# Delta layer: level products in pairs of batches, TensorE's, ScalarE's and VectorE's orders within a turn rewritten, two filler products in level 1

## The chip, the cores and the metric

One Trainium2 chip; the kernel runs on one of its cores. The metric is the device time of one execution in microseconds (us); "the median" is that of three runs. TensorE is the matrix engine (PE in the rows), VectorE is DVE, ScalarE is ACT, GpSimd is POOL, and SP is the queue that issues the DMAs.

## The reference

Two decoder layers on x of shape (4, 256, 256), each with three sublayers and a layer norm behind each sum. Only the first sublayer, a gated delta rule, is touched by the change:

```python
mixed_qkv = silu(causal_depthwise_conv1d(x @ W_qkv, conv_w))      # 4 taps
query, key = l2norm(query), l2norm(key)                           # 16 heads of 128
...
attn = -(einsum('bhcid,bhcjd->bhcij', k_beta, key) * decay_mask)  # strictly lower
attn = fori_loop(1, chunk_size, correction_step, attn) + eye      # inverse of a unit triangular matrix
value_corrected = einsum('bhcij,bhcjd->bhcid', attn, v_beta)
def chunk_step(last_st, c): ...                                   # state carried from chunk to chunk
normed = rmsnorm_gated(core, z, norm_w)
x = layernorm(x + normed @ W_out)
```

The other five sublayers (a quantised product, a mixture of 16 experts, linear attention, cross attention, a feed-forward layer) stand as they were.

## The kernel before

The delta layer (delta_layer) works in 16 turns, one for each key head with its two value heads; the loop of two turns runs seven times, and the last two turns are written out. A sequence of 256 rows is cut into two chunks of 128 (c = 0, 1), so a turn holds four batches (b) x two value heads (h) x two chunks = 16 units. Turn t solves its own units and at the same time makes the inputs of turn t + 1: "more" in the code is that there is a next turn. No scheduler sets an order. Each engine runs its own list, written by hand in its function turn, and semaphores join the lists.

For the next turn, TensorE projects q, k and two halves of v (project, L440), ScalarE copies each out of PSUM and scales the first tap (tap), VectorE adds three more taps (L922), ScalarE takes the silu and squares, and TensorE sums the squares (norms, L451). products then sums the decays by products of bfloat16 (L490 to L495; ScalarE's decays takes the exponential into E), multiplies keys with keys and queries for chunk 0 (L502) and chunk 1 (L507), and project_z the gates between them (L466). VectorE's coefficients turns the products into Bm (the triangular matrices, L956) and Im (L958).

The inverse of each unit's 128 x 128 triangular matrix begins with blocks of 16. SP's move_blocks writes the diagonal blocks of Bm to DRAM (L355) and reads them back with a block in each partition (L357); VectorE inverts them (invert_blocks, L967 to L991); SP writes the inverses (L360) and reads them into UTs[0], U_second and the diagonal of U (L364, L367, L372).

Three levels (16, 32, 64) then join blocks of twice the size. In each, TensorE's level makes a first product for each unit (into half a PSUM tile, L529, L531), VectorE's level copies or masks it into Xs (L1005, L1013, L1017), TensorE makes a second product with Xs (L540, L542), and the result is added or copied into U (VectorE L1024 and L1026; in level 1 ScalarE's extend_u, L763), with 32 x 32 transposes into the next level's UT (turn_u, L1046). A batch's two products share one PSUM bank. Of the output partitions, the first products of levels 0 and 1 and the second ones of levels 1 and 2 take the lower 64, level 2's first the upper 64, level 0's second all.

solve (L552 to L574) applies the inverses and the carried state, VectorE's normalise scales the result, and turn_out and project_out (L584, L594) project it back; add_out (L1090) adds it to x_res. TensorE's order in a turn before is:

```python
for ct in range(4): ... project(t + 1, ct)
level(t, 0); level(t, 1); norms(t + 1); level(t, 2)
solve(t, q, more); products(t + 1, 1 - q); project_z(t + 1, 3, 0, 1)
turn_out(t); project_out(t, 0, 1, 2); turn_v(t + 1, 0, 1, 2, 3); project_out(t, 3)
```

## Time and profile before

| | |
|---|---|
| median of 3 runs | 1970.52 us (1970.38 to 1976.68) |
| the profiled execution | 1975.4 us |
| its span, first to last instruction | 1973.6 us |
| mean granted TensorE clock | 0.956 |
| busy over the span | PE 93%, DVE 65%, ACT 51%, POOL 7% |
| stretch with 14 of the 16 turns | 69.4 us to 1045.1 us of the span |

A row of a timeline has the start in us from the span's start, the time from the first start to the last end of the merged instructions, engine, line, operation, out<-in, shapes and how many (x).
### The profile page before, as it was taken

How to read it: one execution, taken by the hardware profiler on the slowest of the kernel's cores; microseconds unless marked ns; L12 is line 12 of the kernel's file. 1: busy time of each engine (PE TensorE's matmuls, PEld its weight loads, DVE VectorE, ACT ScalarE, POOL GpSimd, SP SyncE). 2: the span in 40 equal slices, each digit the busy share in tenths (PEclk: the TensorE clock that was granted, in tenths of full speed). 3: DMA queues.
4: the chain of work that ended last, by engine and by line, in shares of the span. 5: the costliest groups of instructions: out<-in, count | busy, mean ns of one | idle time of the engine just before them, and what ended most of it. 6: DMA issues, size and time to landing. Idle time of an engine off the chain costs nothing. (4 is left out here: it accounts for less than half of the span.)

```text
span 1973.6 us, 29532 instructions
## 1 busy us (share of the span) xinstructions
PE 1834.4 (93%) x9972; PEld 1329.4 (67%) x9972; DVE 1281.2 (65%) x3325; ACT 1002.5 (51%) x2341; POOL 147.6 (7%) x125
## 2 busy tenths in 40 slices
PE   6899999999999999999999874899999999999897
PEld 3678768777776876877787662455555566776654
DVE  5788888788877878888888758422223544454535
ACT  5667776676666767667767441211111344444411
POOL 1011011101101101110110100100000000000000
PEclk8899999999999999999999886899999999999999
DMA  2101110110111011011011100032232000000010
GB/s 88 33 12 28 40 28 16 35 38 14 27 39 29 15 36 40 7 33 40 15 27 26 22 33 0 26 92 80 89 93 78 27 27 27 13 14 12 20 40 29
DMA packets 134867, 68.45 MB, mean 35 GB/s; under 512 B 108720, under 2 KB 117424, under 8 KB 134448
## 3 DMA queue, kind: packets, MB, share of 16 engines
q1 hardware_dynamic: 134704, 66.45, 13.2%
q8 instruction: 81, 1.33, 0.3%
q14 instruction: 82, 0.67, 0.1%
HBM read 59.01 MB, written 7.41 MB: 34 GB/s over the span
## 5 line engine op out<-in xcount | busy, mean ns | idle before, releaser
L440 PE MATMUL ps<-xT,w_in 128*128 128x512 f32 x512 | 227.3, 602 | 15.1 <-DMA w_in<-in_w_in 7.1
L440 PEld LDWEIGHTS ps<-xT,w_in 128*128 128x128 f32 x512 | 97.7, 193 | 135.1 <-issue 126.9
L1383 PE MATMUL ps<-xT,m_w 128*128 128x512 f32 x400 | 181.4, 596 | 1.1 <-PEq L108 1.1
L922 DVE SCALAR_TENSOR_TENSOR conv<-raw,conv_cur,conv 128x1020 f32<-128x1020 f32 (+2 forms) x96 | 121.8, 1283 | 46.4 <-ACT conv L699 44.1
L1420 ACT ACTIVATE m_sg<-ps 128x512 f32<-128x512 f32 x50 | 29.9, 597 | 220.7 <-PE ps L1383 220.7
L1463 DVE TENSOR_TENSOR m_mid<-ps,m_weight 128x512 f32<-128x512 f32 x44 | 30.4, 692 | 165.4 <-PE ps L1383 165.4
L922 DVE SCALAR_TENSOR_TENSOR vT<-raw,conv_cur,vT 128x1020 f32<-128x1020 f32 (+2 forms) x96 | 135.2, 1409 | 2.3
L1383 PEld LDWEIGHTS ps<-xT,m_w 128*128 128x128 f32 x400 | 76.5, 192 | 76.4 <-issue 73.9
L466 PE MATMUL ps<-w_z,xT 128*128 128x256 f32 x512 | 126.5, 380 | 0.0
L594 PE MATMUL ps<-w_out,E 128*128 128x256 f32 x512 | 115.9, 380 | 0.0
L466 PEld LDWEIGHTS ps<-w_z,xT 128*128 128x128 f32 x512 | 96.4, 191 | 19.6 <-issue 7.7
L1834 ACT ACTIVATE x_pT<-ps 128x512 f32<-128x512 f32 x64 | 38.2, 597 | 134.0 <-PE ps L1747 134.0
L594 PEld LDWEIGHTS ps<-w_out,E 128*128 128x128 f32 x512 | 95.2, 191 | 11.7
L696 ACT ACTIVATE raw<-ps 128x1024 f32<-128x1024 f32 x64 | 65.0, 1016 | 70.7 <-PE ps L440 36.9
L1391 PEld LDWEIGHTS ps<-m_w,m_hid 128*128 128x128 f32 x400 | 75.9, 190 | 31.4 <-issue 23.4
L1391 PE MATMUL ps<-m_w,m_hid 128*128 128x256 f32 x400 | 94.4, 379 | 0.0
L1046 DVE STREAM_TRANSPOSE UT<-U 32x128 f32<-32x128 f32 x256 | 76.7, 300 | 21.2 <-ACT U L763 18.6
L956 DVE SCALAR_TENSOR_TENSOR Bm<-ps,c_neg,E 128x128 f32<-128x128 f32 x256 | 77.4, 344 | 16.1 <-PE ps L507 11.7
L1869 DVE COPY x_oT<-ps 128x512 f32<-128x512 f32 x32 | 22.1, 692 | 97.0 <-PE ps L1757 97.0
L662 POOL TENSOR_TENSOR conv<-out_x,z_silu 128x256 f32<-128x256 f32 x64 | 59.1, 955 | 327.8 <-DVE out_x L1071 327.8
L1862 DVE CUSTOM_DVE_ANT_0 x_hidden<-ps,x_hide 128x256 f32<-128x256 f32 x128 | 48.9, 420 | 47.8 <-PE ps L1739 47.8
L1757 PE MATMUL ps<-x_pT,x_ctxN 128*128 128x256 f32 x256 | 71.3, 401 | 4.5 <-DVE x_res L1874 2.7
(291 smaller groups left out, 4007.6 us busy)
## 6 DMA issues: line engine op xcount, KB each, us to landing
m_w<-in_m_w SPq DMA_DIRECT2D x25, 384.0 KB, 3.3
w_in<-in_w_in SPq DMA_DIRECT2D x16, 512.0 KB, 4.6
m_weight<-m_comb_rows SPq DMA_DIRECT2D x20, 256.0 KB, 4.2
x_w<-in_x_w SPq DMA_DIRECT2D x8, 640.0 KB, 3.8
w_z<-in_w_in SPq DMA_DIRECT2D x16, 256.0 KB, 3.2
w_out<-in_w_out SPq DMA_DIRECT2D x16, 256.0 KB, 2.9
d_blocks_out<-blk_uu SPq DMA_DIRECT2D x16, 256.0 KB, 2.9
f_raw<-in_f_w SPq DMA_DIRECT2D x8, 384.0 KB, 3.0
```

The costliest lines, as they stand in the source:

```text
L440: done = pe.matmul(ps[:, 2 * (ct % 2) + h, :], w_in[:, c, ct * P:(ct + 1) * P], k.xT[:, c, h * 512:(h + 1) * 512], start=c == 0, stop=c == ...
L466: done = pe.matmul(ps[:, tile // 2, (tile % 2) * D:(tile % 2 + 1) * D], k.xT[:, c, tile * P:(tile + 1) * P], w_z[:, c, :], start=c == 0, s ...
L594: done = pe.matmul(ps[:, 4 + b, c * D:(c + 1) * D], osT[:, h, tile * P:(tile + 1) * P], w_out[:, h, :], start=h == 0, stop=h == GQA - 1)
L662: pool.tensor_tensor(os[:, 2 * b + 1, :, :], out_x[:, b, :, :], zs[q][:, 2 * b + 1, :, :], ALU.mult)\
L696: act.activation(raw[:, ct, :], region(ct % 2), ACT.Copy).then_inc(raw_done, 1)
L922: ins = dve.scalar_tensor_tensor(to, src, conv_cur[:, w:w + 1], to, ALU.mult, ALU.add)
L956: dve.scalar_tensor_tensor(Bm[:, unit(b, h, c), :], part(b, 0), c_neg[q][:, 2 * b + c, h:h + 1], E[:, b, h, c, :], ALU.mult, ALU.mult)
L1046: done = dve.transpose(UTs[n + 1][col:col + w, own_u, to:to + w], U[row:row + w, own_u, col:col + w])
L1383: done = pe.matmul(ps[:, 4 + 2 * half + m, :], w_gu[q][:, m, c, :], k.xT[:, c, half * HALF:(half + 1) * HALF], start=c == 0, stop=c == KT - 1)
L1391: done = pe.matmul(ps[:, tile // 2, (tile % 2) * D:(tile % 2 + 1) * D], hid[:, half, j * P:(j + 1) * P], w_down[q], start=isinstance(n, in ...
L1757: done = pe.matmul(ps[:, 4 + b % 2, h * S:(h + 1) * S], ctxN[:, 2 * b + j, :], pT[:, n % 2, j, :], start=j == 0, stop=j == 1)
L1862: done = dve.tensor_tensor_reduce(out=hidden[:, n % 2, c, :], in0=ps[:, n % 2, c * S:(c + 1) * S], in1=hide[:, n // GQA, :], scale=1.0, sc ...
```

## The change

Units are numbered so that the batches of a pair (0 and 1, 2 and 3) can be worked on together (unit, side). The level products of a pair alternate between the lower and the upper 64 output partitions of one bank, and first and second products have banks of their own; level 0's second product joins a pair's two units in one block-diagonal product of 128 rows; level 2 uses 64 of the 128 rows. SP loads U_second in eight DMAs instead of four. The decay sums leave products: they are written to banks 0 to 3 (sum_decays) between the levels, and ScalarE takes their exponentials there, ahead of solve. A half of project 2 and all of project 3 move between level 0's products. keep_busy puts a product of 512 columns and one of 256 into level 1. ScalarE copies raw earlier and takes the silu of v's first half before copy_out; VectorE's order spreads the second convolution's and v's taps, and scales, over the levels and solve, and writes chunk 1's Im behind the last Bm.

```diff
+KEEP_FIRST = (4 * P, 2 * P)
...
-            return b * UC + h * 2 + c
+            return (b % 2 * (B // 2) + b // 2) * UC + h * 2 + c
...
+        def side(b):
+            return slice(b % 2 * (P // 2), (b % 2 + 1) * (P // 2))
...
-                sp.wait_ge(bi_ready, t * B + B)
+                sp.wait_ge(bm_ready, t * B + B)
...
                 for r in range(1, BLK, 2):
-                    sp.dma_start(U_second[half(r), :, half(r)], blocks_out[r, :, 0].rearrange("u j i -> j u i"))\
-                        .then_inc(u_loaded, 16)
+                    for w in range(2):
+                        at = slice(w * (P // 2) + half(r).start, w * (P // 2) + half(r).stop)
+                        sp.dma_start(U_second[at, :, :, at].rearrange("p v i n -> p (v i) n"),
+                                     blocks_out[r, w * (NU // 2):(w + 1) * (NU // 2), 0].rearrange("u j i -> j u i"))\
+                            .then_inc(second_loaded, 16)
...
-            def project(t, ct):
-                if ct >= 2:
+            def project(t, ct, chunks=range(KT)):
+                if ct >= 2 and 0 in chunks:
                     pe.wait_ge(raw_done, t * 4 + ct - 1)
...
-                done.then_inc(proj_ready, 1)
+                if KT - 1 in chunks:
+                    done.then_inc(proj_ready, 1)
...
+            def sum_decays(t, q, *batches):
+                pe.wait_ge(cur_ready, t + 1)
+                for b in batches:
+                    pe.wait_ge(raw_done, t * 4 + 3 + b // 2)
+                    if b == 0:
+                        pe.wait_ge(sse_ready, t + 1)
+                    pe.matmul(ps[:, b, :], id_bf, neg_bf.unsqueeze(1).to_broadcast([P, UC, P]), start=True, stop=False)
...
             def products(t, q, peeled=False):
-                pe.wait_ge(c_ready, t + 1)
                 at = t * B + 1
...
-                project_z(t, B, peeled=peeled)
-                for b in range(B):
-                    pe.wait_ge(decay_ready, at + b)
                     pe.matmul(bank(b), kq[q][:, 2 * b, 0, :], kq[q][:, 2 * b:2 * b + 2, :, :], start=True, stop=True)\
                         .then_inc(kk0_ready, 1)
+                project_z(t, B, peeled=peeled)
                 for b in range(B):
...
-                for b in range(B):
+                for pair in range(B // 2):
                     if n == 0:
-                        pe.wait_ge(x_added, t * B + b + 1)
+                        pe.wait_ge(x_added, t * B + 2 * pair + 2)
                     else:
-                        pe.wait_ge(ut_done, at_ut + b)
+                        pe.wait_ge(ut_done, at_ut + 2 * pair + 2)
+                    if n == LV - 1:
+                        pe.sem_inc(x_seen, 1)
                     for i in range(UC):
-                        u = b * UC + i
-                        if n < LV - 1:
-                            done = pe.matmul(half_tile(b, i)[top], B_second[n][:, u, :], UTs[n][:, u, :], start=True, stop=True)
-                        else:
-                            done = pe.matmul(half_tile(b, i)[low], Bm[:, u, low], UTs[n][:, u, :], start=True, stop=True)
+                        for b in (2 * pair, 2 * pair + 1):
+                            u = unit(b, 0, 0) + i
+                            if n < LV - 1:
+                                done = pe.matmul(half_tile(2 * pair, i)[side(b)], B_second[n][:, u, :], UTs[n][:, u, :],
+                                                 start=True, stop=True)
+                            else:
+                                done = pe.matmul(half_tile(2 * pair, i)[side(b + 1)], Bm[top, u, low], UTs[n][top, u, :],
+                                                 start=True, stop=True)
                     done.then_inc(x_ready, 1)
+                    if n == 1:
+                        keep_busy(bank(2 * pair + 1), KEEP_FIRST[pair])
+            def keep_busy(at, n):
+                pe.matmul(at[:, 0:n], k.c(C_ID), k.xT[:, 0, 0:n], start=True, stop=True)
...
+            def times_second(t, n):
...
+                at = t * XS_OF_TURN + XS_BEFORE[n]
...
+                    pe.wait_ge(second_loaded, t * (16 * BLK) + 16 * BLK)
+                for pair in range(B // 2):
+                    pe.wait_ge(xs_ready, at + (pair + 1 if n == 0 else 2 * pair + 2))
...
                     for i in range(UC):
-                        u = b * UC + i
                         if n == 0:
-                            done = pe.matmul(half_tile(b, i), Xs[n][:, u, :], U_second[:, u, :], start=True, stop=True)
-                        else:
-                            done = pe.matmul(half_tile(b, i)[top], Xs[n][:, u, :], halves(U[:, u, :], n, 1), start=True, stop=True)
-                    done.then_inc(y_ready, 1)
+                            done = pe.matmul(bank(2 * pair + 1).rearrange("p (w u n) -> p w u n", w=2, u=UC)[:, :, i, :],
+                                             Xs[n][:, pair, i, :], U_second[:, pair, i, :], start=True, stop=True)
+                            continue
+                        for b in (2 * pair, 2 * pair + 1):
...
-                        pe.wait_ge(raw_done, t * 4 + 8)
...
+                        pe.wait_ge(decay_ready, (t + 1) * B + B)
...
                 project_z(0, 3, 0, 1)
                 turn_v(0, 0, 1, 2, 3)
             def turn(t, q, more):
                 if more:
                     pe.wait_ge(w_loaded, t * 16 + 32)
-                    for ct in range(4):
-                        if ct < 2:
-                            pe.wait_ge(v_ready, t * 4 + 2 * ct + 2)
+                    for ct in range(2):
+                        pe.wait_ge(v_ready, t * 4 + 2 * ct + 2)
                         project(t + 1, ct)
-                level(t, 0)
-                level(t, 1)
+                    project(t + 1, 2, (0,))
+                times_first(t, 0)
+                if more:
+                    project(t + 1, 2, (1,))
+                times_second(t, 0)
+                if more:
+                    project(t + 1, 3)
+                times_first(t, 1)
+                times_second(t, 1)
                 if more:
                     norms(t + 1)
-                level(t, 2)
+                    sum_decays(t + 1, 1 - q, 1)
+                times_first(t, 2)
+                if more:
+                    sum_decays(t + 1, 1 - q, 2)
+                times_second(t, 2)
+                if more:
+                    sum_decays(t + 1, 1 - q, 3, 0)
                 solve(t, q, more)
...
+                for n, b in enumerate((1, 2, 3, 0)):
+                    act.wait_ge(decay_sum, t * B + n + 1)
+                    act.activation(E[:, b, :, :, :].rearrange("p h c n -> p (h c n)"), ps[:, b, :], ACT.Exp).then_inc(decay_ready, 1)
...
+            def take_cross(t):
...
                 n, o = t + 1, 1 - q
                 if more:
                     act.wait_ge(conv_cur_ready, n + 1)
-                    for ct in range(3):
+                    for ct in range(2):
+                        raw_copy(n, ct)
                         tap(n, ct)
                     silu(n, o, 0)
                     square(n, o, 1)
+                    raw_copy(n, 2)
+                    tap(n, 2)
                     silu(n, o, 1)
                     square(n, o, 0)
+                extend_ut(t)
+                if more:
+                    raw_copy(n, 3)
+                extend_u(t)
+                if more:
+                    act.activation(warm[:], k.const[:, C_ONE:C_ONE + 1], ACT.Exp)
+                if more:
+                    decays(n, o)
+                solve(t, q)
+                if more:
+                    take_cross(n)
                     tap(n, 3)
-                    act.activation(warm[:], k.const[:, C_ONE:C_ONE + 1], ACT.Exp)
-                extend_u(t)
-                solve(t, q)
-                if more:
-                    decays(n, o)
                     root_k(n)
                 squares(t, 0, *range(EARLY, B))
                 squares(t, 1, *range(B))
                 root_out(t)
+                if more:
+                    silu(n, o, 2)
                 copy_out(t)
                 if more:
-                    silu(n, o, 2)
                     gate_z(n, o)
                     silu(n, o, 3)
...
+                        if c:
+                            done.then_inc(bm_ready, 1)
+                        else:
+                            intra(b, c).then_inc(bi0_ready, 1)
+                for b in range(B):
+                    intra(b, 1)
...
+                if n == 0:
+                    dve.wait_ge(u_loaded, t * (16 * BLK) + 16 * BLK)
+                    for pair in range(B // 2):
+                        dve.wait_ge(y_ready, at + 2 * pair + 1)
+                        u = U[:].rearrange("p (w v u) (q z s) -> p v w (u q) z s", w=2, v=B // 2, z=2, s=s)[:, pair, :, :, 1, :]
+                        dve.tensor_tensor(u, u, bank(2 * pair + 1).rearrange("p (w n s) -> p w n s", w=2, s=s), ALU.add)\
+                            .then_inc(u_ready, 2)
+                        for b in (2 * pair, 2 * pair + 1):
+                            turn_u(t, n, b)
...
                 if more:
-                    scales(t + 1, 1 - q)
+                    tap(t + 1, 2, 2)
+                    tap(t + 1, 2, 3)
...
                     taps(n, 0)
+                take_x(t, 0)
+                if more:
                     taps(n, 1)
-                for m in range(LV):
-                    level(t, m)
+                take_y(t, 0)
+                take_x(t, 1)
+                take_y(t, 1)
+                if more:
+                    scales(n, o)
+                take_x(t, 2)
+                take_y(t, 2)
+                if more:
+                    tap(n, 2, 1)
                 solve(t, q, more)
                 if more:
-                    taps(n, 2)
                     coefficients(n, o)
```

TensorE, from the last project to level 0's second product, before; out_x and rhs hold the packed second blocks of Bm, and each row of 8 is two batches:

```order
L440 MATMUL ps<-xT,w_in 128x512 x4
L518 ISA
L520 ISA
L523 REGISTER_ALU
L529 MATMUL ps<-UT,out_x 64x64 x8
L523 REGISTER_ALU
L529 MATMUL ps<-UT,out_x 64x64 x8
L534 ISA
L536 ISA
L540 MATMUL ps<-U_second,Xs 128x64 x4
```

The same place in the change:

```order
L451 MATMUL ps<-xT,w_in 128x512 x2
L535 ISA
L537 ISA
L549 MATMUL ps<-UT,out_x 64x64 x16
L451 MATMUL ps<-xT,w_in 128x512 x2
L568 ISA
L570 ISA
L575 MATMUL ps<-U_second,Xs 128x2x64 x4
L570 REGISTER_ALU
L575 MATMUL ps<-U_second,Xs 128x2x64 x4
L448 REGISTER_ALU
L451 MATMUL ps<-xT,w_in 128x512 x4
```

Half of project 2 now stands between level 0's two products and project 3 behind them, and the second product is eight instructions of twice the columns.

TensorE, from level 1's second product to level 2's first, before:

```order
L542 MATMUL ps<-U,Xs 64x64 x4
L446 REGISTER_ALU
L447 REGISTER_ALU
L451 MATMUL ps<-const,vn 128x2 x8
L525 REGISTER_ALU
L531 MATMUL ps<-UT,Bm 64x64 x4
```

And in the change (L463 is norms, L502 to L507 the decay sum of one batch):

```order
L581 MATMUL ps<-U,Xs 64x64 x8
L458 REGISTER_ALU
L459 REGISTER_ALU
L463 MATMUL ps<-const,vn 128x2 x8
L502 MATMUL ps<-consts_bf 128x512
L504 MATMUL ps<-rows,pick_cur 128x256 x2
L507 MATMUL ps<-pick_cur,rows 128x2x128 x2
L542 REGISTER_ALU
L552 MATMUL ps<-UT,Bm 64x64 x8
```

A decay sum, which stood in products behind solve, is now between norms and level 2, and a row of level products is a pair of batches.

VectorE, from the end of solve to the first coefficients, before:

```order
L1071 TENSOR_TENSOR out_x<-out_x,ps 128x256 x4
L916 REGISTER_ALU
L922 SCALAR_TENSOR_TENSOR vT<-raw,conv_cur,vT 128x4x255
L70 REGISTER_ALU
L922 SCALAR_TENSOR_TENSOR vT<-raw,conv_cur,vT 128x4x254
L70 REGISTER_ALU
L922 SCALAR_TENSOR_TENSOR vT<-raw,conv_cur,vT 128x4x253
L956 SCALAR_TENSOR_TENSOR Bm<-ps,c_neg,E 128x128 x2
L958 TENSOR_TENSOR Im<-ps,E 128x256
```

And in the change, to the last of Im:

```order
L1001 SCALAR_TENSOR_TENSOR vT<-raw,conv_cur,vT 128x4x254
L71 REGISTER_ALU
L1001 SCALAR_TENSOR_TENSOR vT<-raw,conv_cur,vT 128x4x253
L1165 TENSOR_TENSOR out_x<-out_x,ps 128x256 x4
L1028 REGISTER_ALU
L1038 SCALAR_TENSOR_TENSOR Bm<-ps,c_neg,E 128x128 x2
L1029 TENSOR_TENSOR Im<-ps,E 128x256
...
L1038 SCALAR_TENSOR_TENSOR Bm<-ps,c_neg,E 128x128 x8
L1029 TENSOR_TENSOR Im<-ps,E 128x256 x4
```

The taps of v's first half stand ahead of solve's last sums, the coefficients follow these at once, and chunk 1's eight Bm come before its four Im.

## Rows read from the trace of the kernel before

**Rows 1.** The page: busy us of each engine, share of the span, instructions.
```profile
PE 1834.4 (93%) x9972; PEld 1329.4 (67%) x9972; DVE 1281.2 (65%) x3325; ACT 1002.5 (51%) x2341; POOL 147.6 (7%) x125
```

**Rows 2.** Table by stretches: us, busy us (instructions) of each engine, granted clock, DMA share.
```profile
69.40:1045.10 975.70, 953.46 (x6330) 743.87 (x6329) 791.09 (x2019) 686.29 (x1600) 123.75 (x97) 0.97 0.13 28
437.80:441.20 3.40, 3.40 (x34) 3.40 (x34) 3.17 (x12) 2.83 (x4) 1.50 (x1) 0.50 0.03 7
```

**Rows 3.** Groups by line, 69.4 to 1045.1: count, busy us, mean ns, idle before.
```profile
L440 PE MATMUL ps<-xT,w_in 128*128 128x512 f32 x448 | 197.2, 598 | 8.0 <-issue 5.2 <-ACT v L733 2.7
```

**Rows 4.** TensorE's waits, same stretch: us in total, times, longest.
```profile
PE ps L479 <- ACT vT L708: 10.1, 14, 0.7
```

**Rows 5.** Timeline of TensorE in one turn.
```profile
417.83 13.90 PE L440 MATMUL ps<-xT,w_in 128*128 128x512 f32 x32
...
433.93 3.78 PE L540 MATMUL ps<-U_second,Xs 64*128 64x64 f32 x32 [0.20 <-DVE Xs L1005]
437.65 3.55 PE L529 MATMUL ps<-UT,rhs 128*64 128x64 f32 x32
...
443.07 1.95 PE L451 MATMUL ps<-const,vn 128*128 128x2 f32 x16
444.95 1.90 PE L531 MATMUL ps<-UT,Bm 128*64 128x64 f32 x29
...
448.64 2.05 PE L552 MATMUL ps<-v,U 128*128 128x128 f32 x16
...
459.34 0.38 PE L490 MATMUL ps<-consts_bf 128*128 128x512 bf16 x1
...
461.98 1.03 PE L466 MATMUL ps<-w_z,xT 128*128 128x256 f32 x4
```

**Rows 6.** Timeline of TensorE where level 2's groups meet.
```profile
446.74 0.22 PE L542 MATMUL ps<-U,Xs 128*64 128x64 f32 x1
446.74 0.22 PE L531 MATMUL ps<-UT,Bm 128*64 128x64 f32 x1
446.80 0.22 PE L542 MATMUL ps<-U,Xs 128*64 128x64 f32 x1
446.80 0.22 PE L531 MATMUL ps<-UT,Bm 128*64 128x64 f32 x1
446.86 1.86 PE L542 MATMUL ps<-U,Xs 128*64 128x64 f32 x29
```

**Rows 7.** Timeline of SP's DMA issues in the same turn.
```profile
404.56 3.75 SPq L355 DMA_DIRECT2D d_blocks_in<-Bm  x8
411.26 0.34 SPq L357 DMA_DIRECT2D blk<-d_blocks_in  x1
420.96 0.34 SPq L360 DMA_DIRECT2D d_blocks_out<-blk_uu  x1
...
425.70 1.92 SPq L367 DMA_DIRECT2D U_second<-d_blocks_out  x4
427.67 3.88 SPq L372 DMA_DIRECT2D U<-d_blocks_out  x8
```

**Rows 8.** DMA issues, 399 to 440: count, KB each, median us to landing.
```profile
U<-d_blocks_out SPq DMA_DIRECT2D x8, 16.0 KB, 1.9
```

**Rows 9.** Timeline of VectorE in the same turn.
```profile
402.29 0.61 DVE L956 SCALAR_TENSOR_TENSOR Bm<-ps,c_neg,E 128x128 f32<-128x128 f32 x2 [0.35 <-PE ps L507]
...
413.36 0.18 DVE L967 COPY blk_uu<-blk 128x8 f32<-128x8 f32 x1 [1.86 <-DMA blk<-d_blocks_in]
...
420.55 0.38 DVE L991 COPY blk_uu<-blk_uu 128x256 f32<-128x256 f32 x1
420.84 2.48 DVE L1090 TENSOR_TENSOR x_res<-x_res,ps 128x512 f32<-128x512 f32 x4
...
438.26 1.25 DVE L1046 STREAM_TRANSPOSE UT<-U 32x128 f32<-32x128 f32 x4
439.55 2.42 DVE L1013 COPY Xs<-ps 32x128 f32<-32x128 f32 x8
```

More of the change, by code:

```diff
@@ L239, in delta_layer @@
         U, UTs = sb("U", [P, NU, P]), [sb(f"UT{s}", [P, NU, P // 2]) for s in OUTER]
-        U_second = sb("U_second", [P // 2, NU, P // 2])
-        Xs = [sb("Xs0", [P // 2, NU, P])] + [sb(f"Xs{s}", [P, NU, P // 2]) for s in OUTER[1:]]
+        U_second = sb("U_second", [P, B // 2, UC, P])
+        Xs = [sb("Xs0", [P, B // 2, UC, P])] + [sb(f"Xs{s}", [P, NU, P // 2]) for s in OUTER[1:]]
         vn0, vn0s, rhs1, out_x = (sb(n, [P, B, GQA, P]) for n in ("vn0", "vn0s", "rhs1", "out_x"))
@@ new lines, in times_second @@
+                            continue
+                        for b in (2 * pair, 2 * pair + 1):
+                            u = unit(b, 0, 0) + i
+                            if n < LV - 1:
+                                done = pe.matmul(half_tile(2 * pair + 1, i)[side(b)], Xs[n][:, u, :], halves(U[:, u, :], n, 1),
+                                                 start=True, stop=True)
+                            else:
+                                done = pe.matmul(half_tile(2 * pair + 1, i)[side(b)], Xs[n][low, u, :], U[low, u, low],
+                                                 start=True, stop=True)
+                            if i == UC - 1:
+                                done.then_inc(y_ready, 1)
@@ L545, in solve @@
+                    if n == 0:
+                        done.then_inc(y_ready, 2)
             def solve(t, q, more):
@@ L991, in invert_blocks, with take_x @@
                 dve.tensor_copy(blk_ut, blk_u.rearrange("p j i -> p i j")).then_inc(blk_done, 1)
-            def level(t, n):
+            def take_x(t, n):
+                s, low = OUTER[n], slice(P // 2, P)
+                mask = k.c(C_MT, P // 2)
+                for pair in range(B // 2):
+                    dve.wait_ge(x_ready, t * (2 * LV) + 2 * n + pair + 1)
+                    if n == 0:
+                        dve.tensor_tensor(Xs[n][:, pair].rearrange("p u (q w s) -> p u q w s", w=2, s=s)[:, :, :, 0, :],
+                                          bank(2 * pair, 2 * P).rearrange("p (u q s) -> p u q s", u=UC, s=s),
+                                          mask.rearrange("p (q s) -> p q s", s=s).unsqueeze(1).to_broadcast([P, UC, P // (2 * s), s]),
+                                          ALU.mult).then_inc(xs_ready, 1)
+                        continue
+                    for b in (2 * pair, 2 * pair + 1):
+                        x = Xs[n][:, unit(b, 0, 0):unit(b, 0, 0) + UC, :]
+                        if n < LV - 1:
+                            y = bank(2 * pair, 2 * P).rearrange("p (u s) -> p u s", u=UC)[side(b)]
+                            for q in range(P // (2 * s)):
+                                done = dve.tensor_copy(x[2 * s * q + s:2 * s * (q + 1), :, q * s:(q + 1) * s],
+                                                       y[q * s:(q + 1) * s, :, q * s:(q + 1) * s])
+                            done.then_inc(xs_ready, 1)
+                        else:
+                            dve.tensor_copy(x[low], bank(2 * pair, 2 * P).rearrange("p (u s) -> p u s", s=s)[side(b + 1)])\
+                                .then_inc(xs_ready, 1)
```

137 lines of the change are left out of this document (59 added, 78 removed).

## The prediction

> **What bounds the kernel now.** I read the page's busy shares first [rows 1]: over the whole span TensorE is busy 93%, VectorE 65%, ScalarE 51%. An average over unlike stages says little, so the table by stretches comes next. In the 975.7 us in which the delta layer's turns repeat, TensorE is busy 953.5 us, VectorE 791.1, ScalarE 686.3 [rows 2]. One turn projects with 32 records of 128x512 [rows 5], and the stretch holds 448 of them [rows 3]: 14 turns, **69.7 us each**. TensorE's queue therefore sets the turn, and what it still loses is of two kinds. It waits 22.2 us in 14 turns (975.7 less 953.5), nearly half of it in front of the transposes of v, for ScalarE [rows 4]; and its mean granted clock is 0.97. The clock has two levels, and a stretch at 0.50, the 1.2 GHz level, lies right in the level products of a turn [rows 2]; a mean of 0.97 is 6% of the time at half speed, 4.2 us a turn, of which 2.1 us are lost. The timeline of one turn's TensorE [rows 5] then gives the length of each section, and the timelines of the DMA queue [rows 7] and VectorE [rows 9] what runs beside it.
>
> **The level products.** A turn has six groups of 16 small products, 32 records each. At the high clock a record with 64 stationary columns takes 0.058 us (29 of them in 446.86 to 448.64, 1.78 us, less the 0.09 below) [rows 5, 6], so five groups cost 5 x 1.86 = 9.3 us; the second group of level 0, with 128 stationary columns, takes 437.65 - 433.93 = 3.72 us [rows 5]. Together 13.0 us. The change sends the products of two batches alternately to the two halves of the array's columns. Whether halves run at once is shown where one group ends and the next begins: a record of L531 (upper output half) and one of L542 (lower) start together at 446.74 and again at 446.80 [rows 6], two records in 0.06 us instead of one. So I price five groups at half, 4.65 us. Level 0's second group becomes 16 records with 128 moving columns, which by L552's 16 records is 1.9 us [rows 5]. That is 6.5 us: **6.5 us less work**. The two full-width products add: a record of 512 columns starts every 13.90 / 32 = 0.43 us [rows 5], a product is two records, so 0.86 + 0.43 = **1.3 us more**. TensorE's queue alone would then end a turn in 69.7 - 6.5 + 1.3 = 64.5 us, and in 62.4 if the clock never fell.
>
> The Trainium skill (TensorE: Matmul & The Clock Gate, Part 3, The mechanism) says that a weight load overlaps running products only where the row group differs, and these column halves share their rows. By that the pairing would save little more than level 0's wider product; the second rival works this out, and the rows at 446.74 speak against it.
>
> **The loop that takes over.** A turn also holds a chain that returns to itself: block inverses written to DRAM, read back into U, levels, solve, the next turn's products and coefficients, blocks out and back, inversion. Before, U's landing was covered by the project run of 13.9 us. Now only half of that run stands ahead of level 0. I add the chain up for the changed order.
>
> - *Inverse to U landed.* The inverse is done at 420.93 (420.55 + 0.38) [rows 9], its store is issued at 420.96, and the last of 8 issues for U leaves the queue at 431.55 [rows 7], having begun half a microsecond earlier; it lands 1.9 after its issue [rows 8], at 433.0. That is 12.1 us. U_second now takes eight issues instead of four ahead of U, 0.49 each (3.88 / 8): +2.0. **14.1 us**.
> - *U landed to the solve.* VectorE adds a pair in one instruction of 512 elements, 0.7 by the 512-wide adds [rows 9], and transposes it, 1.25 for four [rows 9]; twice that is 3.9. The eight copies of level 1 take 2.4 [rows 9]; the second pair's product behind them about 0.7. At 7.0 us TensorE is free for what stands behind in its queue: norms 444.95 - 443.07 = 1.9, four decay sums of (461.98 - 459.34) / 4 = 0.66 each [rows 5], two groups of level 2, 0.93 each: 6.4. **13.4 us**. VectorE's level 2 copies and ScalarE's exponentials lie beside these.
> - *Solve.* Unchanged, 459.34 - 448.64 = **10.7 us** [rows 5].
> - *Solve to the last block of Bm.* The decay sums are no longer here, nor the third convolution's three taps ahead of the coefficients: four products of 0.86, a z tile of 0.86, then four times z tile and half-width product, 1.3 each; from the last product's start Bm needs about 0.6 to begin and 0.61 to end [rows 9]. **10.3 us**.
> - *Bm to inverse.* From the first block's issue at 404.56 [rows 7] to 420.93: **16.4 us**. The four Im masks now behind Bm cost nothing: VectorE waited 1.86 for the block to land [rows 9], and they take 4 x 0.33. Without that cover the inversion would start 1.3 later.
>
> Sum 64.9 us. This is longer than TensorE's own 64.5, and far longer than its 62.4, so **the loop sets the new turn**, and TensorE gets waits of some microseconds ahead of level 0's second group and of level 1.
>
> Two costs come on top. A group that follows one of another stationary shape starts late: norms and what follows stand 1.88 apart where 16 x 0.112 is 1.79 [rows 5], 0.09. A turn had six such changes and gets twelve, nearly all in the loop: +0.5. The Trainium skill (TensorEngine Tiling, Key Properties) says that changing the tiling mode drains the engine; the 0.09 of the row agrees with that. The clock: between level 1's products, the norms and level 2 little of the array works, so I expect a fall in some turns, now on the loop. At half speed 3.4 us [rows 2] cost at most 1.7; at least nothing. I take 0.7, a fall in four turns of ten, as the two products are dense work there. **66.1 us a turn, 3.6 less.**
>
> Edits costed at nothing: the moved silu of v's first half with its table load fills ScalarE's wait for the transposes of the output; if that were shorter, copies of the output would come half a microsecond late. The weight loads stand behind four more issues on SP's queue and come 2 us later; the first is needed a whole project run away, the last at the next turn's start. The wait of project 3, now queued behind level 0's second group and so behind U_second, delays ScalarE's last raw copy, which VectorE's taps need only after the solve. x_seen has no waiter. Fewer, longer x semaphores only join waits that end together.
>
> Fifteen turns have a successor: 15 x 3.6 = 54 us. The last turn has no cover and the same chain; I leave it, like the first stage, at nothing. The profiled execution took 1975.4 us, and 1975.4 - 54 = 1921.4; it lies 4.9 above the median of 1970.5, so **1916.5 us** in runs like those.
>
> **The rivals.**
>
> *The clock stays low longer.* For it: the fall sits in the level products now [rows 2], and the change cuts the dense project run into pieces with waits between. The Trainium skill (TensorE: Matmul & The Clock Gate, What's actually happening) calls the throttled state the default, which activity releases; by that the new waits would cost clock. Against it: project pieces, decay sums and two filler products now stand between the levels. Two stretches of 3.4 us on the loop cost 3.4: 64.9 + 0.5 + 3.4 = 68.8, 0.9 less than now, x 15 = 13: 1957 us.
>
> *The halves don't run at once.* Then the change doesn't do what it says. The levels keep 13.0 - 1.8 = 11.2 us of work, 1.3 are added, 0.5 for shape changes: 69.7 - 1.8 + 1.3 + 0.5 = 69.7: 1970 us. Against it stand the starts at 446.74 and 446.80; for it, that only these few records in a turn show it.
>
> *The low clock takes the whole of levels and products (slower).* Place: from level 0's second group to the solve, where 15 us of TensorE's work then stand, with waits that had no place in the old dense order. Price: each microsecond of that work at half speed costs another on the loop. It decides from 69.7 - 65.4 = 4.3 us lost per turn, 8.6 us at half; with four stretches, 13.6 us, 6.8 are lost: 72.2, 2.5 more than now, x 15 = 38: 2008 us. For it: one or two such stretches occur per turn already. Against it: the clock came back in every turn so far, or its mean could not be 0.97 [rows 2].
>
> **How the numbers follow.** Forecast 0.80, first rival 0.09, second 0.06, third 0.05. The forecast's own bounds: no fall, no shape cost and a chain shorter by what VectorE's wait for the block holds (half of 1.86) give 64.0, 5.7 less, x 15 = 85: 1885; a fall of 1.7 in every turn and DMA landings 0.8 later give 67.9, 27 us: 1943. Between 1888 and 1948 lie nearly all of the forecast and a part of the first rival, some 8 in 10. A difference of 0.3% (6 us) is about what runs of this kernel can tell. Faster: forecast, first rival and a sixth of the second, 0.90; the same 0.05; slower 0.05.
>
> **What would show it.** In the changed profile: turns of about 66 us; pairs of level records starting together, their groups near 0.93 us; TensorE waiting a microsecond or so ahead of level 0's second group, and VectorE's first add to U released by the DMA; solve starting about 13.4 us after U lands, and the last Bm 10.3 us after the solve; fewer stretches at half clock. I am wrong if level groups keep 1.8 us, if VectorE's add waits for TensorE, not the DMA, or if half clock covers more than 6% of the turns.

## The result and the profile after

The changed kernel takes 1948.03 us, median of four runs (1946.18 to 1951.86); the kernel before took 1971.95 in the runs beside it. The ratio is 0.9877, interval 0.9853 to 0.9902: faster by 1.2%, 24 us, where 54 were forecast. The profiled execution took 1946.61 us, with a span of 1944.8 and a mean granted clock of 0.946.

The page's first line, as in [rows 1]:

```profile
PE 1785.4 (92%) x9780; PEld 1244.6 (64%) x9780; DVE 1257.4 (65%) x3261; ACT 994.2 (51%) x2293; POOL 132.6 (7%) x125
```

TensorE has 49 us less to do than before, and the span is 29 us shorter. The table by stretches, columns as in [rows 2]: the 14 turns from the second start of project to the last; one turn in which the clock did not fall to half speed; one in which it did; and that fall itself.

```profile
68.98:1018.93 949.95, 912.06 (x6162) 668.25 (x6162) 768.21 (x1959) 677.82 (x1557) 109.76 (x97) 0.95 0.13 28
474.46:538.14 63.68, 62.08 (x440) 45.87 (x441) 53.72 (x140) 46.81 (x110) 7.92 (x7) 1.00 0.14 31
607.88:677.09 69.21, 66.86 (x440) 49.20 (x441) 53.84 (x140) 47.29 (x110) 7.88 (x7) 0.93 0.14 28
633.58:643.80 10.22, 10.22 (x92) 8.20 (x92) 5.34 (x12) 3.73 (x9) 0.00 (x0) 0.50 0.00 1
```

A turn takes 949.95 / 14 = **67.85 us**, against 69.7 before: 1.84 less, not 3.6. The granted clock went down from 0.97 to 0.95: a tenth of the turns' time is at half speed, 6.7 us a turn, where it was 6%. A stretch at half speed is called a fall from here on. The turn lengths, from the starts of project, are of two kinds:

```
no fall in the turn's levels:   66.06 65.22 66.01 63.68 63.82                      mean 65.0
a fall in the turn's levels:    71.73 68.72 67.74 69.74 69.21 69.96 69.58 69.77 68.71   mean 69.5
```

TensorE in the turn without a fall that starts at 474.46; starts count, as in [rows 5].

```profile
483.24 1.15 PE L549 MATMUL ps<-UT,out_x 128*64 128x64 f32 x32
484.32 1.98 PE L451 MATMUL ps<-xT,w_in 128*128 128x512 f32 x4
...
496.42 1.95 PE L463 MATMUL ps<-const,vn 128*128 128x2 f32 x16
...
498.97 1.15 PE L552 MATMUL ps<-UT,Bm 64*64 64x64 f32 x32
500.06 0.39 PE L502 MATMUL ps<-consts_bf 128*128 128x512 bf16 x1
...
500.81 1.50 PE L584 MATMUL ps<-U,Xs 64*64 64x64 f32 x32
502.25 0.39 PE L502 MATMUL ps<-consts_bf 128*128 128x512 bf16 x1
...
503.58 1.95 PE L598 MATMUL ps<-v,U 128*128 128x128 f32 x16
...
514.17 3.60 PE L519 MATMUL ps<-kq 128*128 128x512 f32 x8
```

The same places in the turn with a fall:

```profile
625.91 0.69 PE L549 MATMUL ps<-UT,rhs 128*64 128x64 f32 x16 [0.75 <-DVE UT L1139]
...
630.41 0.69 PE L581 MATMUL ps<-U,Xs 128*64 128x64 f32 x16 [0.55 <-DVE Xs L1098]
631.02 1.95 PE L463 MATMUL ps<-const,vn 128*128 128x2 f32 x16
...
633.58 1.97 PE L552 MATMUL ps<-UT,Bm 64*64 64x64 f32 x32
...
641.32 3.16 PE L598 MATMUL ps<-v,U 128*128 128x128 f32 x16
```

A paired group of 32 records takes 484.32 - 483.24 = 1.08 us, or 500.06 - 498.97 = 1.09. On one half alone it takes the 1.86 that the forecast read from [rows 5, 6], so the halves of the columns do run at once. In the second list the clock falls at 633.58, behind the norms. From there to solve TensorE needs 641.32 - 633.58 = 7.7 us instead of 503.58 - 498.97 = 4.6, and solve starts slow as well.

The loop in the turn without a fall, from VectorE's timeline: the inverse (L1077), the first add to U (L1115, which waits for U to land), the last Bm (L1038), the next inverse.

```profile
474.74 0.38 DVE L1077 COPY blk_uu<-blk_uu 128x256 f32<-128x256 f32 x1
...
489.27 0.69 DVE L1115 TENSOR_TENSOR U<-U,ps 128x512 f32<-128x512 f32 x1 [0.38 <-DMA U<-d_blocks_out]
...
523.86 0.61 DVE L1038 SCALAR_TENSOR_TENSOR Bm<-ps,c_neg,E 128x128 f32<-128x128 f32 x2 [0.68 <-PE ps L525]
...
539.84 0.39 DVE L1077 COPY blk_uu<-blk_uu 128x256 f32<-128x256 f32 x1
```

From one inverse to the next, 475.12 (474.74 + 0.38) to 540.23, are 65.1 us; the five turns without a fall take 64.3 to 65.2, counted in this way. Some waits of the 14 turns (engine, line, who was waited for: us in total, times, longest):

```profile
PE ps L549 <- DVE UT L1139: 10.6, 25, 0.9
...
PE ps L575 <- DMA U_second<-d_blocks_out: 1.6, 3, 0.7
...
DVE U L1115 <- DMA U<-d_blocks_out: 8.7, 10, 2.1
```

VectorE's add to U is released by the DMA in ten of 14 turns, and TensorE waits behind it for UT ahead of level 1.

### The profile page after: what moved, and what is told of

Same layout as the page of the kernel before. It is cut to its first block and busy times, and to the rows that moved or that the text cites. A ratio compares the mean times of both kernels' runs of the same rounds, so it can differ in the third digit from the quotient of the medians.

```text
span 1944.8 us, 29203 instructions
## 1 busy us (share of the span) xinstructions
PE 1785.4 (92%) x9780; PEld 1244.6 (64%) x9780; DVE 1257.4 (65%) x3261; ACT 994.2 (51%) x2293; POOL 132.6 (7%) x125
## 3 DMA queue, kind: packets, MB, share of 16 engines
q1 hardware_dynamic: 135728, 66.45, 13.4%
## 5 line engine op out<-in xcount | busy, mean ns | idle before, releaser
L451 PE MATMUL ps<-xT,w_in 128*128 128x512 f32 x512 | 233.0, 604 | 13.3 <-DMA w_in<-in_w_in 7.1
L1001 DVE SCALAR_TENSOR_TENSOR vT<-raw,conv_cur,vT 128x1020 f32<-128x1020 f32 (+2 forms) x96 | 122.0, 1271 | 1.7
L1038 DVE SCALAR_TENSOR_TENSOR Bm<-ps,c_neg,E 128x128 f32<-128x128 f32 x256 | 77.4, 343 | 51.9 <-PE ps L525 45.2
L753 ACT ACTIVATE raw<-ps 128x1024 f32<-128x1024 f32 x64 | 65.1, 1017 | 48.8 <-DVE conv_cur L948 32.5
L802 ACT ACTIVATE E<-ps 128x512 f32<-128x512 f32 x64 | 38.2, 597 | 80.9 <-PE ps L507 80.2
```

Of the source, the lines that this page charges most:

```text
L451: done = pe.matmul(ps[:, 2 * (ct % 2) + h, :], w_in[:, c, ct * P:(ct + 1) * P], k.xT[:, c, h * 512:(h + 1) * 512], start=c == 0, stop=c == ...
L753: act.activation(raw[:, ct, :], region(ct % 2), ACT.Copy).then_inc(raw_done, 1)
L802: act.activation(E[:, b, :, :, :].rearrange("p h c n -> p (h c n)"), ps[:, b, :], ACT.Exp).then_inc(decay_ready, 1)
L1001: ins = dve.scalar_tensor_tensor(to, src, conv_cur[:, w:w + 1], to, ALU.mult, ALU.add)
L1038: done = dve.scalar_tensor_tensor(Bm[:, unit(b, h, c), :], part(b, 0), c_neg[q][:, 2 * b + c, h:h + 1], E[:, b, h, c, :], ALU.mult, ALU.mult)
```

## The experiments

Theory: without a fall the turns are as forecast, and the time missing is that of the falls; they come from what TensorE does between level 1 and the norms, where little but products of 64 and 2 columns stands in its queue. Rivals: the falls have another cause; the halves or the orders bring less than priced; the DMA loop is not what sets the turn. All ratios are to the kernel before, in the runs beside each; "turn" is the mean of 14, "clock" their granted clock, and the last column counts turns, all three in the profiled run.

| | median us | ratio, interval | turn | clock | turns with a fall in the levels |
|---|---|---|---|---|---|
| the kernel before | 1972.0 | 1 | 69.69 | 0.97 | 12 of 14 |
| the change | 1948.0 | 0.9877, 0.9853 to 0.9902 | 67.85 | 0.95 | 9 of 14 |
| e1_no_fill | 1995.9 | 1.0113, 1.0091 to 1.0135 | 71.57 | 0.88 | 14 |
| e2_fill_norms | 1936.3 | 0.9815, 0.9798 to 0.9833 | 67.40 | 1.00 | 1 |
| e3_in_order | 1962.3 | 0.9958, 0.9936 to 0.998 | 68.81 | 0.95 | 9 |
| e4_second_on_act | 1986.8 | 1.0077, 1.0048 to 1.0107 | 71.09 | 0.94 | 10 |
| e5_sums_early | 1950.5 | 0.9912, 0.988 to 0.9944 | 68.28 | 0.94 | 14 |
| e6_sums_early_fill | 1953.3 | 0.9917, 0.9889 to 0.9945 | 68.18 | 0.96 | 13 |
| e7_one_fill | 1925.5 | 0.9779, 0.9753 to 0.9804 | 66.39 | 1.00 | 0 |
| e8_second_twice | 1999.4 | 1.0145, 1.0116 to 1.0175 | 71.34 | 0.97 | 0, but 13 ahead of level 0's second product |
| e9_fill_in_wait | 1952.0 | 0.9893, 0.9872 to 0.9915 | 68.05 | 0.96 | 9, one of them in level 1 |
| e10_in_order_fill | 1939.2 | 0.9824, 0.9808 to 0.9841 | 67.34 | 1.00 | 0 |
| e11_one_sum_early | 1928.8 | 0.9765, 0.9745 to 0.9785 | 66.45 | 0.99 | 3 |
| e12_before_fill | 2007.6 | 1.0156, 1.0121 to 1.019 | 71.72 | 0.97 | 10 |

**e1_no_fill**, the two products of the change taken out.

```diff
-                    if n == 1:
-                        keep_busy(bank(2 * pair + 1), KEEP_FIRST[pair])
```

> Leaves out the two filler products in level 1. Theory (the clock falls after level 1 because little of the array works from level 1 to the norms): without the fillers the fall comes in nearly every turn instead of ten in fifteen, 4 to 5 us more in those turns, less the 1.3 us of the products where they were not beside a wait: 1955 to 1975 us, half clock over more than 10% of the turns. Rival (the fillers do nothing for the clock): half clock stays near 10% and the turn loses part of the 1.3 us: 1935 to 1945 us.

1995.9 us, slower than the kernel before. The first turn, in the table by stretches (the 14 turns; what stands ahead of the fall; the fall) and TensorE's timeline:

```profile
69.10:1071.11 1002.01, 950.16 (x6106) 708.37 (x6105) 767.93 (x1959) 678.79 (x1557) 109.67 (x97) 0.88 0.12 27
89.22:92.20 2.98, 1.09 (x29) 0.91 (x29) 2.75 (x11) 1.53 (x2) 2.04 (x1) 0.99 0.51 176
92.20:109.30 17.10, 16.75 (x141) 13.61 (x138) 8.99 (x27) 7.28 (x18) 0.00 (x0) 0.50 0.01 1
```

```profile
90.60 0.69 PE L549 MATMUL ps<-UT,rhs 128*64 128x64 f32 x16 [1.33 <-DVE UT L1137]
91.84 0.89 PE L579 MATMUL ps<-U,Xs 128*64 128x64 f32 x16 [0.56 <-DVE Xs L1096]
```

With the waits of level 1 open, TensorE works 1.09 of the 2.98 us ahead of 92.20; the clock falls 20 to 23 us into every turn, and in 13 of 14 stays low for 17.1 us, through levels and solve. So the two products, priced at 1.3 us of work and little else, are worth 3.7 us a turn (71.57 - 67.85). The theory of the clock stands, but it priced the falls too low: the time is 21 us beyond its upper end.

**e2_fill_norms** and **e7_one_fill**, a product of 512 columns ahead of and in the middle of the norms (the diff), or in the middle alone (tile == NT // 2).

```diff
                 for tile in range(NT):
+                    if fill and tile in (0, NT // 2):
+                        keep_busy(bank(2), 4 * P)
                     done = pe.matmul(ps[:, 0, 2 * tile:2 * tile + 2], sq[:, tile, :], middle, start=True, stop=True)
```

> Adds two products of 512 columns inside the norms, 0.86 us each on the loop, so 1.7 us a turn at the high clock. Theory: dense work stands right ahead of where the clock fell, the fall goes in most turns (5 us each in ten of fifteen, 3.3 a turn on the mean), net 1 to 1.6 us a turn: 1925 to 1935 us, half clock under 4% of the turns. Rival (the fall does not hang on what stands there): falls stay, 1.7 us a turn more: 1970 to 1975 us.

> The change with one product of 512 columns in the middle of the norms instead of two. Theory: if one holds the clock as two did, it saves 0.86 us and a change of shape a turn: 66.4 us, 1920 to 1926 us. Rival: falls come back in a third of the turns or more: 1930 to 1942 us.

e2: one short fall in 14 turns, 1936.3, 1.3 beyond the theory's upper end. e7: none, 1925.5, turns of 66.39. TensorE at the norms in e7, and the row of its 14 turns:

```profile
623.49 1.05 PE L465 MATMUL ps<-const,vn 128*128 128x2 f32 x8
624.41 1.10 PE L561 MATMUL ps<-xT,const 128*128 128x512 f32 x2
625.35 0.95 PE L465 MATMUL ps<-const,vn 128*128 128x2 f32 x8
```

```profile
68.26:997.76 929.50, 884.22 (x6189) 645.45 (x6189) 768.65 (x1959) 676.69 (x1557) 109.54 (x97) 1.00 0.14 29
```

The product costs 625.35 - 624.41 = 0.94 us on the loop and buys the whole clock: 1.46 us a turn net of its own cost. The second one of e2 costs its 1.0 and buys nothing. The theory stands. e7's interval lies below that of the change, so it beats both kernels.

**e3_in_order** and **e10_in_order_fill**, the same products, but one batch after the other instead of alternating; in e10 with e7's product, so with a steady clock.

```diff
-                    for i in range(UC):
-                        for b in (2 * pair, 2 * pair + 1):
+                    for b in (2 * pair, 2 * pair + 1):
+                        for i in range(UC):
```

> The level products of a pair in the order of the batches, no longer alternating between the two output halves; everything else as in the change. Theory (alternating halves run at once): five groups take 1.8 us instead of 0.93 again, 4 to 4.5 us a turn of work, of which at least 3 lie on the loop: 1985 to 2010 us. Rival (the halves bring little, the gain came from the orders): 1945 to 1955 us.

> Level products in the order of the batches and one product of 512 columns in the norms, so that the clock is steady and the pairing alone is compared, against 1925.5 us and turns of 66.4 us with pairing. Theory as the prediction had it (each group 0.8 us shorter, all on the loop but for the waits): 2 to 3 us a turn, 1955 to 1970 us. Rival (VectorE's copies and transposes between the groups set the pace, the pairing is worth a group or so): 0.5 to 1.2 us a turn, 1933 to 1944 us.

e3 came out at 1962.3, between the two expectations, with nine falls like the change. e10 is the clean comparison: 67.34 against 66.39 us a turn, 0.95, the rival's range. Level 0's first group in e10:

```profile
618.24 1.54 PE L551 MATMUL ps<-UT,out_x 128*64 128x64 f32 x32
619.71 1.99 PE L451 MATMUL ps<-xT,w_in 128*128 128x512 f32 x4
```

In order it takes 1.47 us, not 1.86, so the groups overlap in part where the batch, and with it the half, changes; alternating saves 0.39 here. It does not save that everywhere: level 1's second groups take 633.32 - 631.47 = 1.85 here and 623.49 - 621.64 = 1.85 in e7, where TensorE waits 0.55 between them for VectorE's copies.

**e4_second_on_act**, U_second issued from ScalarE's queue, at the end of its turn, behind a wait for the stored inverses.

```diff
-                        sp.dma_start(U_second[at, :, :, at].rearrange("p v i n -> p (v i) n"),
...
+            def load_second(t):
+                act.wait_ge(inv_stored, t * 16 + 16)
...
+                        act.dma_start(U_second[at, :, :, at].rearrange("p v i n -> p (v i) n"),
...
                     pack(n)
+                    load_second(n)
```

> The eight loads of U_second are issued from ScalarE's queue, at the end of its turn, so SP issues U 3.9 us earlier. Theory (the loop through DRAM sets the turns at full clock): U lands 3 to 4 us earlier and the turns at full clock fall from 64-66 to TensorE's own 61 to 62.5; if the falls of the clock stay as they are, 1905 to 1925 us. Rival (the falls alone set the time, the loop does not): no more than 5 us less. ScalarE's copy of the first projection waits for the issues, at most 2 us in which TensorE's third projection could wait.

Slower, 1986.8. ScalarE's timeline and TensorE's wait:

```profile
365.37 3.77 ACTq L858 DMA_DIRECT2D U_second<-d_blocks_out  x8
369.68 1.02 ACT L747 ACTIVATE raw<-ps 128x1024 f32<-128x1024 f32 x1 [6.81 <-PE ps L445]
```

```profile
PE ps L445 <- ACT raw L747: 30.0, 14, 2.6
```

ScalarE's first copy of raw stands behind the issues, and TensorE's third projection waits 2.1 us a turn for it. Even the one turn without any fall took 67.8. This run could not test the loop: it put another wait in its place.

**e8_second_twice**, e2 with the eight loads of U_second issued again into a buffer that nothing reads, ahead of U.

```diff
+        again = sb("again", [P, B // 2, UC, P])
...
+                        sp.dma_start(again[at, :, :, at].rearrange("p v i n -> p (v i) n"),
```

> With the two products in the norms (steady clock), the eight loads of U_second are issued a second time, into a buffer that nobody reads, ahead of U: 3.9 us more on SP's queue in the way to U. Theory (the loop through DRAM sets the turn): nearly all of it is added to each turn: 3 to 4 us x 15, 1980 to 2000 us. Rival (TensorE's queue sets the turn, the loop has slack): under 1.3 us a turn, 1936 to 1955 us.

1999.4 us; the turn is 71.34 - 67.40 = 3.94 longer, and the only turn without any fall 3.0. Waits of TensorE and VectorE in the 14 turns:

```profile
PE ps L584 <- DMA again<-d_blocks_out: 50.6, 14, 5.0
...
PE ps L558 <- DVE UT L1148: 2.8, 8, 0.9
...
DVE U L1124 <- DMA U<-d_blocks_out: 68.1, 14, 6.4
```

In e2, VectorE's wait is:

```profile
DVE U L1117 <- DMA U<-d_blocks_out: 16.9, 14, 2.2
```

The time is in the theory's range: what is put on SP's queue ahead of U comes out at the turn's end nearly whole. But the edit holds TensorE back as well. Its second products of level 0 (L584) now wait for the loads that nothing reads too, 50.6 / 14 = 3.6 us a turn, and behind them it waits for UT only eight times. VectorE's wait for U grew from 1.2 to 4.9 us a turn. So a later U and a longer TensorE queue act together here, and this run alone does not separate them.

**e5_sums_early** and **e6_sums_early_fill**, three decay sums in level 1 in the place of the products; e6 with e7's product in the norms.

```diff
-                        keep_busy(bank(2 * pair + 1), KEEP_FIRST[pair])
+                        sum_decays(t + 1, 1 - q, pair + 1)
...
+                    if n == 1 and pair == 0 and more:
+                        sum_decays(t + 1, 1 - q, 3)
```

> No filler products. The decay sums of batches 1, 2 and 3 stand in level 1 in their place, real work where TensorE waits for VectorE; only batch 0's stays behind level 2. Theory: about 1.9 us of sums leave the loop, a turn at full clock falls from 65 to 63; the sums are dense enough to hold the clock over level 1, but from the norms to the solve less stands than before, so falls come in about as many turns as in the change: 1915 to 1935 us. Rival (the clock needs the dense work right at the norms): a fall in nearly every turn as without fillers, 1945 to 1975 us.

> The same with one product of 512 columns in the middle of the norms. Theory: the clock holds in nearly all turns, the product costs 0.86 us on the loop: turns of 64 to 65 us, 1890 to 1910 us, faster than the change and than the two fillers in the norms. Rival (one such product isn't enough without the sums behind it): falls in half of the turns, 1925 to 1940 us.

Both theories missed: 1950.5 and 1953.3. Falls came in all turns of e5, as its rival had it (1945 to 1975), and in 13 of e6, beyond its rival too; they are shorter than in the change. Waits came that had not been there, in e5:

```profile
PE ps L584 <- DVE Xs L1101: 13.4, 14, 1.0
PE ps L502 <- ACT raw L752: 12.9, 14, 1.1
```

The sum into bank 2 needs ScalarE's last copy of raw, 0.9 us a turn, and without the sums between them level 2's second group waits 1.0 for VectorE's copies, which the sums had covered. Taking work off the loop only showed the waits under it. e6's one turn without a fall, 66.51, is no shorter than e7's mean.

**e9_fill_in_wait**, the additional product ahead of the norms instead of in them, between level 1's second products; it starts 229.67 - 228.00 = 1.7 us before the norms in the rows below, where e7's starts 624.41 - 623.49 = 0.9 behind their start.

```diff
+                    if n == 1 and pair == 0:
+                        keep_busy(bank(0), 4 * P)
```

> The change with one more product of 512 columns between the two pairs of level 1's second products, where TensorE waits 0.55 us for VectorE's copies, and none in the norms. Theory (dense work anywhere between level 1's first products and level 2 holds the clock): half of the product lies in the wait, turns of 65.5 to 66 us, 1905 to 1920 us. Rival (it has to stand later, in the norms, right ahead of the fall): falls in a third of the turns or more, 1930 to 1950 us.

The rival stands: 1952.0, and falls in 9 of 14 turns of the profiled run, which took 1941.8. TensorE in one of them; the clock falls at 232.83, inside L552:

```profile
226.76 0.70 PE L559 MATMUL ps<-xT,const 128*128 128x256 f32 x2
227.39 0.69 PE L581 MATMUL ps<-U,Xs 128*64 128x64 f32 x16
228.00 1.13 PE L559 MATMUL ps<-xT,const 128*128 128x512 f32 x2
229.06 0.69 PE L581 MATMUL ps<-U,Xs 128*64 128x64 f32 x16
229.67 1.95 PE L463 MATMUL ps<-const,vn 128*128 128x2 f32 x16
...
232.23 1.50 PE L552 MATMUL ps<-UT,Bm 64*64 64x64 f32 x32
233.66 0.61 PE L502 MATMUL ps<-consts_bf 128*128 128x512 bf16 x1
```

There is no idle time in these rows up to the fall, nor in those left out between them: the clock fell under an engine that had been busy without a break for 6 us.

**e11_one_sum_early**, e7 with batch 1's sum in the place of the second filler only.

```diff
+                    if n == 1 and pair == 1 and more:
+                        sum_decays(t + 1, 1 - q, 1)
```

> With one product of 512 columns in the norms: the decay sum of batch 1 takes the place of level 1's second filler product, the first filler stays. Theory: 0.66 us less on the loop and the clock holds: 65.5 to 66 us a turn, 1912 to 1918 us. Rival (the sums behind the norms hold the clock too): falls in a part of the turns, 1925 to 1940 us.

1928.8, and both were partly right. The 11 turns without a fall take 65.7 us, 0.7 less than e7's, as priced; three turns fall and give it back. Its interval overlaps e7's.

**e12_before_fill**, the kernel before with two products of 256 columns in level 0.

```diff
                     pe.wait_ge(xs_ready, at + b)
+                    if n == 0 and b % 2:
+                        pe.matmul(bank(b)[:, 2 * P:4 * P], k.c(C_ID), k.xT[:, 0, 0:2 * P], start=True, stop=True)
```

> The kernel before with two products of 256 columns in level 0's second products, nothing else. Theory (its falls too came from the little work of these narrow products): the falls, worth about 2.1 us a turn, go in most turns, and TensorE works 0.9 to 1.2 us more: 1950 to 1962 us, so that a third or so of what the change can bring with a steady clock was to be had without it. Rival (they do nothing there): 1984 to 1990 us.

The theory fell: 2007.6, beyond the rival's range as well, with the clock as it was (0.97) and turns 2.0 us longer. The products take 0.63 each (950.27 - 949.64 below), 1.3 a turn. The other 0.7 are for the most part work too and not waits, as TensorE's busy time grew by (980.40 - 953.46) / 14 = 1.9 us a turn; what it is, isn't shown in full.

```profile
69.05:1073.07 1004.02, 980.40 (x6386) 754.20 (x6385) 790.58 (x2019) 685.80 (x1600) 123.38 (x97) 0.97 0.13 27
```

```profile
949.64 0.70 PE L538 MATMUL ps<-xT,const 128*128 128x256 f32 x2
950.27 2.00 PE L542 MATMUL ps<-U_second,Xs 64*128 64x64 f32 x16
```

## Why the prediction was wrong

**The step that failed is the clock term**, "I take 0.7, a fall in four turns of ten, as the two products are dense work there", at 1.7 us a fall. Falls came in nine of 14 turns, and each cost 69.5 - 65.0 = 4.5 us: 2.9 a turn. A fall lasts 10.2 us mostly, three times the 3.4 of [rows 2], and lies on the loop in the turn shown: level 2, the sums and the first part of solve, 5.1 us of lost work, of which some lies in waits. The trace of the kernel before already warned of it: it has a fall in 12 of its 14 turns, of 3.4 us in seven and of 6.8 us in five, and the forecast took one of 3.4 us, in four turns of ten. The 2.2 us by which the term was too small, times 15, are 33 us, and 1916.5 + 33 = 1949.5, where 1948.0 was measured. e7 shows it from the other side: with the clock held, a turn takes 66.39, or 65.4 without the product's 0.94, which is the forecast's 64.9 + 0.5. One of the prediction's own signs of being wrong came, too: half clock covers 10% of the turns' time, not at most 6%.

The mechanism was the first rival's, the clock low for longer on the loop, priced at 68.8 a turn and 1957 us, and given a chance of 0.09. Its argument against itself, that pieces of project, sums and fillers stand between the levels, was the mistake: the fillers stand ahead of the norms, and e9 shows that a product ahead of them does not help, while e7 shows that one in their middle does. The Trainium skill (TensorE: Matmul & The Clock Gate, What's actually happening) calls the low state the default that activity releases; e1, e2 and e7 agree with that, with falls in 14, 1 and 0 of 14 turns. The Trainium skill's table of the two states, in the same section, names idleness as what brings the low state back; e9's fall came behind 6 us without idle time, and here the measurement decides.

**The loop** was right in its sum, 65.1 against 64.9, or 65.4 with the changes of shape. Its parts stand beside the forecast so, from the rows above; errors of 0.9 and 0.6 in two of them cancel in part, so that the sum agrees better than they do:

| | forecast | measured, turn at 474.46 |
|---|---|---|
| inverse to U landed | 14.1 | 489.27 - 475.12 = 14.2 |
| U landed to solve | 13.4 | 503.58 - 489.27 = 14.3 |
| solve | 10.7 | 514.17 - 503.58 = 10.6 |
| solve to last Bm | 10.3 | 524.47 - 514.17 = 10.3 |
| Bm to inverse | 16.4 | 540.23 - 524.47 = 15.8 |

The second row holds some of the shape changes that the forecast added apart, and level 2's second group, which is 502.25 - 500.81 = 1.44 wide, probably because VectorE's copies are late. Waits of some microseconds were forecast ahead of level 0's second group and of level 1. Nearly all came ahead of level 1, and they are smaller, 10.6 us in 14 turns against 1.6 ahead of level 0's second group, as U_second mostly lands in time and U does not. That the loop sets the turn rests on its sum and on these waits: the DMA releases VectorE's add to U in ten of the 14 turns, and in all 14 of e2, while TensorE idles (949.95 - 912.06) / 14 = 2.7 us a turn. e8 fits it, but is no proof by itself.

**The pairing**: the halves run at once, as the rows at 446.74 said, and the second rival falls. 0.93 was forecast for a group and 1.08 came; 0.09 of the difference is the change of shape, which the forecast priced apart. The Trainium skill (TensorE: Matmul & The Clock Gate, Part 3, The mechanism) lets weight loads overlap only where the row group differs; by that rule alone, alternating halves on the same rows would save little, and 1.08 us against 1.86 on one half and 1.47 in order decides otherwise. Alternating is worth 0.95 us in the turn (e10 against e7), less than five times the 0.39 of a group, since a part of the saved work stood beside waits. What the two halves bring against one isn't measured in the turn, as the groups of e10 still overlap in part.

**The third rival** did not come: in the change no fall lasted beyond 13.7 us and no turn beyond 71.7. Without the two products it nearly does: e1 has 17.1 us at half clock and 71.57 us a turn.

Left open: why in the change some turns fall and others don't, since their work is the same. The waits do not tell them apart: ahead of level 1 TensorE waits 0.6 to 1.1 us in the turns with a fall and 0.1 to 1.1 in those without, and in e7, where none falls, 0.6 to 2.1. Open is also why two products did nothing for the clock in e12.

## What to carry to other kernels

When a change thins out the work between two dense stretches, price the clock first: look at what TensorE does ahead of the place where it could fall, also where the rows show no idle time, and price a fall at its whole length, with all that stands on the path there. A filler product is not to be weighed by its own time; one of 0.94 us in the middle of the norms was worth 2.4 us a turn, and the same one 2.6 us earlier, ahead of the norms, nothing. And work that is taken off the path shows only if no wait lies beneath it, as the decay sums did.

## What the runs showed of the hardware

- The clock fell behind 6 us in which TensorE had no idle time (e9, from 226.76; products of 512, 256, 64 and 2 columns). Busy time ahead does not tell the falls apart: TensorE was busy for 6.84 of the 8.42 us ahead of a fall in the change, for 7.23 of the 8.42 us in the same place of e7 without one, and for 8.13 of the 8.40 us ahead of the fall in e9:

```profile
625.16:633.58 8.42, 6.84 (x90) 4.98 (x90) 7.70 (x27) 6.51 (x14) 3.35 (x2) 1.00 0.26 86
```

```profile
617.63:626.05 8.42, 7.23 (x87) 4.86 (x87) 7.25 (x24) 7.06 (x14) 3.39 (x2) 1.00 0.22 74
```

```profile
224.50:232.90 8.40, 8.13 (x109) 5.58 (x106) 7.00 (x26) 6.25 (x14) 3.36 (x2) 1.00 0.20 64
```

- Once low, the clock stayed low through level 2, the sums and the first products of solve: 10.2 us in the change, from 633.58 to 643.80, and 17.1 us in e1.
- Two groups on different column halves overlap even where they only follow each other: 1.47 us for 32 records in order, against 1.86 on one half.
